# Adapter loads in two groups with signals of their own, and a new order of early work on ScalarE

### What is the reference?

```python
def cond(x, slot, W, b, lora_As, lora_Bs):           # the part the change touches
    base = einsum('bti,oi->bto', x, W) + b
    h = einsum('bti,bir->btr', x, lora_As[slot])     # first rows, "la"
    return base + einsum('btr,bro->bto', h, lora_Bs[slot]) * 2.0   # second rows, "lb"

x = x + attention(cond(x, itok), Wq, Wk, Wv, Wo, bo)  # rope, causal softmax
x = x + mixture_of_experts(polyval(coeffs, x), ...)   # 3 experts, the top 2 of each row
```

### Which lines change?

The first rows (la) and the second rows (lb) of the adapters get semaphores of their own, and each of the two issuing engines issues its four la loads ahead of its four lb loads. ScalarE issues the two loads of biases and the load of the identity behind its first eight roundings. It rounds la before x's later half, and VectorE takes la's remainder ahead of packing the angles. ScalarE rounds no weight chunk ahead of the rounding of lb; it rounds chunks 0 to 3 after the first swap, and chunks 4 and 5 after the second.

```diff
@@ load_adapters
             eng.wait_ge(s_slots, 16)
+            slot_of_row = []
             for r in rows:
                 slot = eng.value_load(slots[0:1, r:r + 1], min_val=0, max_val=lora_As.shape[0] - 1)
                 eng.dma_start(la_raw[:, r * KT * R:(r + 1) * KT * R],
-                              lora_As[bass.ds(slot, 1)].rearrange("a (p c) r -> p (a c r)", c=KT)).then_inc(s_lora[rows[0] // HB], 16)
+                              lora_As[bass.ds(slot, 1)].rearrange("a (p c) r -> p (a c r)", c=KT)).then_inc(s_la[rows[0] // HB], 16)
+                slot_of_row.append((r, slot))
+            for r, slot in slot_of_row:
                 eng.dma_start(lb_rows(r // HB, 0)[r % HB * R:(r % HB + 1) * R, :],
-                              lora_Bs[bass.ds(slot, 1)].rearrange("a r o -> (a r) o")).then_inc(s_lora[rows[0] // HB], 16)
+                              lora_Bs[bass.ds(slot, 1)].rearrange("a r o -> (a r) o")).then_inc(s_lb_rows[rows[0] // HB], 16)
@@ scalar
             for k in range(KT):
                 act.dma_start(W_sb[:, k * C:(k + 1) * C], W_T[:, k]).then_inc(s_WT[k], 16)
-            for to, src in ((bias_rows[0:KT, :], bias.rearrange("(k p) -> k p", p=P)),
-                            (bias_rows[KT:KT + NE * KT, :], b1.rearrange("e (k p) -> (e k) p", p=P))):
-                act.dma_start(to, src).then_inc(s_bias_rows, 16)
-            act.dma_start(ident[:], c_ident).then_inc(s_ident, 16)
...
             early = [i for i, c in enumerate(CHUNKS) if c[0] == -6]
+            for to, src in ((bias_rows[0:KT, :], bias.rearrange("(k p) -> k p", p=P)),
+                            (bias_rows[KT:KT + NE * KT, :], b1.rearrange("e (k p) -> (e k) p", p=P))):
+                act.dma_start(to, src).then_inc(s_bias_rows, 16)
+            act.dma_start(ident[:], c_ident).then_inc(s_ident, 16)
+            for half in range(2):
+                act.wait_ge(s_la[half], 16 * HB)
+            for half in range(2):
+                ins = act.copy(la_hl_v[:, half, 0], la_raw_v[:, half])
+            ins.then_inc(s_la_hi, 1)
             act.wait_ge(s_x_late, 16)
             for i in range(8, 12):
                 part(i)
-            for half in range(2):
-                act.wait_ge(s_lora[half], 16 * B)
-            for half in range(2):
-                ins = act.copy(la_hl_v[:, half, 0], la_raw_v[:, half])
-            ins.then_inc(s_la_hi, 1)
-            for i in early[:2]:
-                split_hi(i)
             for half in range(2):
                 act.wait_ge(s_lb[half], 16)
                 act.copy(lb_hi[half][:], lb_raw[half][:]).then_inc(s_lb_hi, 1)
...
             swap_u(0)
-            for i in early[2:6]:
+            for i in early[:4]:
                 split_hi(i)
             swap_u(1)
+            for i in early[4:6]:
+                split_hi(i)
             act.wait_ge(s_bias, 2)
@@ vector
             for i in range(8):
                 part(i)
 
+            dve.wait_ge(s_la_hi, 1)
+            for half in range(2):
+                ins = dve.tensor_tensor(la_hl_v[:, half, 1], la_raw_v[:, half], la_hl_v[:, half, 0].bitcast(F32), ALU.subtract)
+            ins.then_inc(s_la_lo, 1)
             dve.wait_ge(s_angles, 16 * 4)
...
             for i in range(8, 12):
                 part(i)
-            dve.wait_ge(s_la_hi, 1)
-            for half in range(2):
-                ins = dve.tensor_tensor(la_hl_v[:, half, 1], la_raw_v[:, half], la_hl_v[:, half, 0].bitcast(F32), ALU.subtract)
-            ins.then_inc(s_la_lo, 1)
@@ gpsimd
             load_adapters(pool, (0, 1, 2, 3))
-            pool.wait_ge(s_lora[0], 16 * B)
+            pool.wait_ge(s_lb_rows[0], 16 * HB)
             pool.dma_start(lb_rows(0, 1), lb_rows(0, 0)).then_inc(s_lb[0], 16)
-            pool.wait_ge(s_lora[1], 16 * B)
+            pool.wait_ge(s_lb_rows[1], 16 * HB)
             pool.dma_start(lb_rows(1, 1), lb_rows(1, 0)).then_inc(s_lb[1], 16)
```

More of the change, by code:

```diff
@@ L284, in adaln_attention_moe @@
         s_zero = sem("s_zero")
-        s_x, s_slots, s_lora = sem("s_x"), sem("s_slots"), [sem("s_lora0"), sem("s_lora1")]
+        s_x, s_slots = sem("s_x"), sem("s_slots")
+        s_la, s_lb_rows = [sem("s_la0"), sem("s_la1")], [sem("s_lb_rows0"), sem("s_lb_rows1")]
         s_WT, s_x_early, s_x_late = ([sem(f"s_WT{k}") for k in range(KT)], [sem(f"s_x_early{k}") for k in range(KT)],
```

### Where does the old version spend its time?

One profiled execution on the slowest core, in us unless ns is written; L12 is line 12 of the kernel. 1 busy time (PEld: TensorE's weight loads), 2 busy tenths in 40 slices (PEclk: granted clock), 3 DMA queues, 4 the chain that ended last, 5 costly groups with the idle time before them and its releaser, 6 DMA issues. The chain is left out here.

```text
span 713.0 us, 12187 instructions
## 1 busy us (share of the span) xinstructions
PE 704.2 (99%) x3675; PEld 594.1 (83%) x3675; DVE 426.2 (60%) x991; ACT 458.2 (64%) x1250; POOL 474.9 (67%) x463
## 2 busy tenths in 40 slices
PE   8999999999999999999999999999999999999998
PEld 6788888888888888888888888888878888787887
DVE  4733655555555555555555567866737765897754
ACT  4656556656666676666566666777766674896553
POOL 4788789668777987796566756867799775730000
PEclk9999999999999999999999999999999999999999
DMA  9625012102221332131111210122133332400101
GB/s 274 167 58 185 0 31 62 58 15 60 75 75 30 88 104 75 34 87 59 31 30 30 61 44 26 51 74 75 30 104 100 110 103 79 142 2 1 59 17 45
DMA packets 52321, 49.08 MB, mean 69 GB/s; under 512 B 4434, under 2 KB 38882, under 8 KB 52258
## 3 DMA queue, kind: packets, MB, share of 16 engines
q1 hardware_dynamic: 50994, 46.39, 21.8%
q10 hardware_dynamic: 752, 1.12, 0.5%
q0 software_dynamic: 512, 0.79, 0.4%
HBM read 45.93 MB, written 2.10 MB: 67 GB/s over the span
## 5 line engine op out<-in xcount | busy, mean ns | idle before, releaser
L748 ACT ACTIVATE probs<-probs,neg_max 128x64 f32<-128x64 f32 (+1 forms) x256 | 93.0, 364 | 135.1 <-DVE neg_max L1115 135.1
L1246 POOL TENSOR_TENSOR W_lo<-raw,W_hi 128x512 fp32r<-128x512 f32 x132 | 170.9, 1315 | 5.1 <-ACT W_hi L580 5.0
L1305 POOL TENSOR_TENSOR probs<-probs,row_inv 128x128 f32<-128x128 f32 (+1 forms) x128 | 62.2, 507 | 127.3 <-DVE row_inv L907 127.3
L1327 PE MATMUL psum<-hT_hi,W_hi 128*128 128x512 f32 x320 | 130.0, 406 | 0.0
L1329 PE MATMUL psum<-hT_hi,W_lo 128*128 128x512 f32 x320 | 125.3, 391 | 0.0
L1328 PE MATMUL psum<-hT_lo,W_hi 128*128 128x512 f32 x320 | 125.1, 391 | 0.0
L1276 POOL TENSOR_TENSOR rot_s<-rot_s,tables 128x512 f32<-128x512 f32 x80 | 103.3, 1292 | 2.6 <-ACT rot_s L622 2.1
L1482 PE MATMUL psum<-W_hi,oT_hi 128*128 128x512 f32 x256 | 100.9, 394 | 0.9 <-ACT oT_hi L705 0.4
L1483 PE MATMUL psum<-W_lo,oT_hi 128*128 128x512 f32 x256 | 100.1, 391 | 0.0
L1080 DVE TENSOR_TENSOR acc<-psum,acc 128x512 f32<-128x512 f32 x64 | 43.9, 686 | 80.4 <-PE psum L1487 80.3
L580 ACT CAST W_hi<-raw 128x512 fp32r<-128x512 f32 x132 | 78.9, 637 | 13.8 <-DMA raw<-in_L_attn_Wq 5.7
(11 more groups left out here) (225 smaller groups left out, 1457.7 us busy)
## 6 DMA issues: line engine op xcount, KB each, us to landing
raw<-in_L_attn_Wq SPq DMA_DIRECT2D x48, 256.0 KB, 2.9
raw<-in_L_attn_Wo SPq DMA_DIRECT2D x48, 256.0 KB, 2.8
raw<-in_L_ffn_w SPq DMA_DIRECT2D x20, 256.0 KB, 2.8
raw<-in_L_attn_Wk SPq DMA_DIRECT2D x12, 256.0 KB, 2.8
raw<-in_L_attn_Wv SPq DMA_DIRECT2D x12, 256.0 KB, 2.9
acc<-in_x SPq DMA_DIRECT2D x4, 512.0 KB, 4.9
out<-acc SPq DMA_DIRECT2D x7, 256.0 KB, 2.0
b_bc<-in_L_ffn_b SPq DMA_DIRECT2D x2, 768.0 KB, 5.7
```

Of the source, the lines that this page charges most:

```text
L748: ins = act.activation(part, part, ACT.Exp, bias=neg_max[:, col:col + 1], accum_out=row_sum[:, col:col + 1])
L1246: pool.tensor_tensor(packed_view(lo, kind), split_view(raw_of(i), kind), packed_view(hi.bitcast(F32), kind), ALU.subtract).then_inc(s_lo, 1)
L1327: pe.matmul(to, s_h, m_h, start=first and i == 0, stop=False)
```

### How fast was the old version?

| what | us |
|---|---|
| median of 3 runs (714.97 to 715.93) | 714.99 |
| the profiled execution: its own time | 714.92 |
| its span in the profile | 713.0 |
| TensorE busy | 704.2 (99%) |
| ScalarE busy | 458.2 (64%) |
| VectorE busy | 426.2 (60%) |
| GpSimd busy | 474.9 (67%) |
| ScalarE issues biases and identity | 2.74 to 4.52 |
| ScalarE's table load, then its first rounding | 4.55, 5.84 |
| GpSimd issues its last second row | 9.79 |
| x's later half lands, ScalarE rounds it | 14.85 |
| GpSimd issues the copies of the second rows | 16.35, 16.99 |

### What happened to the run time?

Run time went up by 0.79%.

The kernel after takes 720.97 us (median of 4 runs, 720.53 to 721.35), the kernel before, run beside it, 715.23 us: a ratio of 1.0079, 95% interval 1.0067 to 1.0091. It is 5.7 us slower, that is 0.8%.

A forecast was written before the change was run, and what follows sets the result against it. TensorE, busy 99% of the span, was taken to bound the kernel; the early start was absorbed, and condition outputs 3.5 us later gave 714.99 + 3.5, written as 718.4 us, range 716.8 to 719.6; slower had chance 0.82.

The forecast's parts named there:

- the earlier start of ScalarE would be absorbed: TensorE's first real product some 0.8 us sooner, but nothing gained, as the correction products at 26.17 us wait for the adapter chain.
- The forecast of this wait, 1.6 us: Ahead of TensorE's first correction product: it would wait 1.6 us instead of 0.81 us.
- the adapters' second rows would not land earlier: ScalarE's wait at 20.68 us for the second rows' copies stays, as the last is issued no earlier than before.
- The way to a faster kernel that the prediction named: Second rows' copies land about 3 us earlier, swaps, loads and outputs move up: 713.5 us; chance of faster 0.08.
- the moved roundings are the loss, by this path: Two roundings moved behind the first swap delay GpSimd's subtractions, chunk 5's load and the condition outputs, by 3.5 us.
- The load's term: Chunk 5's load ahead of the condition outputs: loads take 3.8 to 4.1 us, so it lands at about 30.2 us.
- the bad case: Loads of the late chunks landing in 4.7 us: the cost would be 4.4 us.
- everything behind is built on it: 714.99 + 3.5: From TensorE's first projection, near 34.3 us instead of 30.82 us, the 3.5 us delay reaches the end: 718.4 us.

### Why was the prediction wrong?

The main cause of the measured outcome: the change took the roundings of weight chunks 0 and 1 out of an idle time of ScalarE at 17.55 us and put them behind the first swap, at 23.42 us. ScalarE works in program order, and chunks 4 and 5 still had to be rounded ahead of the condition outputs, as in the kernel before. But chunks 4 and 5 use the buffers of chunks 0 and 1 and can be loaded only when GpSimd is done with those; so chunk 5's load was issued at 26.75 us instead of 21.12 us. ScalarE stood until it landed at 31.5 us, the outputs started at 32.10 us instead of 27.31 us, and TensorE waited 4.24 us for them. With only this order changed in the kernel before, it took 721.6 us, the whole loss; with only this order put back in the kernel after, 715.5 us against 715.3 us. With chunks 4 and 5 rounded behind the first four outputs and all else as in the kernel after, it took 716.3 us, so the standing ahead of the outputs is 4.7 of the 5.7 us, with the clock's share (below) in it. The Trainium skill states the ground rule in "PSUM — Partial Sum Buffer", under Engine vs sequencer instructions: "ScalarE/VectorE/GpSimdE queues are strict FIFO". The trace agrees: the outputs' operands were ready by 28.6 us, and the outputs started at 32.10 us, behind a rounding that waited 2.54 us.

Point by point:

- That the earlier start of ScalarE would be absorbed held. TensorE's first real product came 1.35 us sooner (0.8 had been forecast), and the first correction product waited 1.65 us instead of 0.81 us and started at 26.55 us instead of 26.17 us. The forecast of this wait, 1.6 us, came out by luck: it carried the whole 0.8 us to that place, while in the trace 0.7 of the 1.35 us was gone at 18 us, where TensorE waited 0.44 us for the angles that the change lets VectorE pack later, 0.5 us of the lead was left ahead of the wait, and the product itself came 0.4 us later. With the weight order put back, all the other parts of the change together gave a ratio of 1.0004 (0.9994 to 1.0014).
- That the adapters' second rows would not land earlier held: they were rounded at 21.06 us, before at 20.68 us. The way to a faster kernel that the prediction named, these rows 3 us sooner, did not come about: only the first rows move ahead, and the last second row is issued no sooner (GpSimd's four are out at 10.2 us, before at 10.3 us).
- That the moved roundings are the loss, by this path, held in each link up to the load. (That ScalarE "now" rounds chunks 4 and 5 ahead of the outputs is no news: it did so before, at 24.3 and 25.0 us, when they had landed.) GpSimd began chunk 0 at 24.17 us (forecast 23.8), and chunk 5's load was issued at 26.75 us (forecast 26.4).
- The load's term was mis-sized. The prediction let it land in 3.8 us, at 30.2 us; it took 4.79 us and landed at 31.5 us. It had named 4.7 us as the bad case, and took for the likely one the medians of such loads in the first 45 us. The nearest rows of the kernel before were a better guide: there too a pair of loads, 1.3 us apart, follows a pause of the queue, at 25.12 and 26.4 us, and they landed in 2.9 and 4.7 us. In the kernel after, chunk 4's load, issued 1.25 us ahead of chunk 5's, landed in 2.8 us. So the projection started at 35.60 us and not at 34.3 us: 0.3 us from the later second rows, 1.0 us from the load. The Trainium skill's fit in "DMA: Bandwidth & Descriptors", under "Anatomy of one DMA — SWDGE (gpsimd) path", for loads that GpSimd issues, would be 2.0 us plus 0.6 us for 256 KB, 2.6 us as an estimate; these loads are issued by SyncE, and the trace shows 2.8 us for one and 4.79 us for the other.
- The step that failed outright is "everything behind is built on it: 714.99 + 3.5" (the sum is 718.5; it was written as 718.4). The delay was carried on with nothing added to it, and no reason was given for that. But the idle stretch of 4.24 us was followed by a granted clock of 0.50 (1.2 GHz) for some 3.3 us of the projection, 1.6 us of work lost: with 14 unneeded products in the wait the clock stayed at 1.00 and the kernel took 719.3 us instead of 721.0 us, and 719.3 us lies inside the range of the forecast. The Trainium skill describes it in "TensorE: Matmul & The Clock Gate", Part 1: "the default state is throttled, and activity releases the throttle". The trace agrees: 0.50 after the gap, 1.00 again at 40 us.

The sum as it came out: 4.8 us until the first projection and 1.6 us by the clock make the 6.4 us seen at the first scores. The two executions whose traces these are took 721.35 and 714.92 us, which is 6.4 us apart as well; the first is 0.4 us above its kernel's median and the other 0.3 us below, so the medians differ by less, 5.7 us. The forecast of 3.5 us had the right path to the projection; against the traces it was short by 1.3 us ahead of the projection and by 1.6 us of clock behind it.

### What carries over to other kernels?

Ahead of moving work on an engine that runs in order, ask of every item in front of a critical one not what it takes but when its operand lands; if its load waits for a buffer, it lands as much later as the work that frees this buffer is moved back (chunk 5's load was issued 5.6 us later here, as chunk 0 was subtracted 5.8 us later). An idle time filled with work that frees buffers is worth keeping, even though the work itself looks as if it had slack. And where a wait on TensorE is expected to reach some 4 us, as here, add the price of the clock behind it (1.6 us here), or fill it with products into a free bank. When a load's time decides, read the rows of the loads that stand as it will stand, not the median of all.

### What did the runs show of the hardware that was not expected?

- Gaps of 1.65, 1.85 and 1.01 us on TensorE left the granted clock at 1.00; gaps of 4.24 and 3.93 us were followed by 0.50. No run had a gap between 1.85 and 3.93 us. In the kernel before with only the order of the weight roundings changed it was 0.69 in the window from 36 us, 0.50 in the next two, 0.61 from 39 us and 1.00 from 40 us.
- Two loads of 256 KB from the same queue, issued 1.25 us apart behind a pause, landed in 2.8 and 4.79 us. A like pair, issued between 25.1 and 27.2 us, stands in all six kernels that were measured: the first landed in 2.6 to 2.9 us, the second in 4.3 to 4.8 us. Why the second is slower is open: it was under way together with the load ahead of it and with the next one behind it, and no run took either away.
- An earlier start on TensorE, with 715 us to go, was worth nothing measurable: the first real product came at 5.56 us instead of 7.04 us in the kernel that kept the change except for the weight order, and its ratio is 1.0004 (0.9994 to 1.0014). TensorE spent the gain in waits before 26.3 us, most of it at the first correction product.
